# Attention probability pass: value products of two tiles in a row, then the scores of the next two

### What is the reference?

```python
x = x + einsum('bij,bjk->bik', T[steps - 1], x)
x = x + einsum('bnh,boh->bno', x, weight[subjects]) + bias[subjects][:, None]
# attention: queries from seq2, keys and values from x, one extra self score
score_prev = where(mask, einsum('bhqd,bhkd->bhqk', q, k[:, :, :l1]) * SCALE, -inf)
score_self = (q * k_self).sum(-1, keepdims=True) * SCALE
w = softmax(concatenate([score_prev, score_self], -1))
attn = einsum('bhqk,bhkd->bhqd', w[..., :-1], v) + w[..., -1:] * v_self
x = x + attn @ Wo + bo
x = x + einsum('bti,bio->bto', x, W3[cats]) + b3[cats][:, None]
```

### What does the change do?

The scores of the next tiles are no longer made after the products of every tile but after those of the odd tiles only, and then for two tiles. The order of TensorE was V0 S2 V1 S3 V2 S4 V3 S5 V4 S6 V5 S7 V6 M V7 and becomes V0 V1 S2 S3 V2 V3 S4 S5 V4 V5 S6 S7 V6 M V7 (V: value and ones products, S: scores, M: the work ahead of tile 7). No instruction is added or taken away on any engine, and the buffers are the same.

```diff
                         mm.then_inc(probs_used, 1)
-                        if t + 2 < TILES:
+                        if t % 2 and t + 2 < TILES:
+                            prob_scores(t + 1)
                             prob_scores(t + 2)
```

### Where does the old version spend its time?

One profiled execution on the slowest core, in us unless ns is written; L12 is line 12 of the kernel. 1 busy time (PEld: TensorE's weight loads), 2 busy tenths in 40 slices (PEclk: granted clock), 3 DMA queues, 4 the chain that ended last, 5 costly groups with the idle time before them and its releaser, 6 DMA issues.

```text
span 1508.9 us, 19317 instructions
## 1 busy us (share of the span) xinstructions
PE 1437.6 (95%) x6816; PEld 902.3 (60%) x6816; DVE 847.8 (56%) x895; ACT 574.8 (38%) x786; POOL 375.7 (25%) x284
## 2 busy tenths in 40 slices
PE   5999999999999999999999999999999999999988
PEld 4864557556575656755477545674557655575635
DVE  4534775367644675456764457634675357654653
ACT  3224532344423453234531454224532344423433
POOL 1301324123231223221241223402324123231212
PEclk9799999999999999999999999999999999999989
DMA  5331323313232232222323222241223313231220
GB/s 165 97 105 46 80 61 94 90 42 85 72 96 70 54 92 90 84 53 65 92 83 91 53 71 65 88 105 45 77 63 91 91 42 84 64 100 48 51 62 28
DMA packets 75498, 114.53 MB, mean 76 GB/s; under 512 B 19759, under 2 KB 19887, under 8 KB 75464
## 3 DMA queue, kind: packets, MB, share of 16 engines
q1 hardware_dynamic: 75208, 113.82, 27.6%
q10 hardware_dynamic: 256, 0.26, 0.1%
HBM read 55.02 MB, written 8.41 MB: 42 GB/s over the span
## 4 chain that ended last, share of the span: by engine, by line
PE 74%; DVE 16%; issue 4%; ACT 3%; DMA 1%; POOL 1%; DVEq 0%; SPq 0%; ACTq 0%
PE pv L511 17%; PE sc L413 15%; PE gb L332 13%; PE gb L333 12%; PE gb L334 12%; DVE mx L804 5%; DVE x_s L731 2%; PE dn L458 2%; DVE xres L755 2%; DVE den L779 2%; DVE xres L752 2%; ACT num L573 1%; ACT den L572 1%; PE pv L479 1%; DVE x_s L733 1%
## 5 line engine op out<-in xcount | busy, mean ns | idle before, releaser
L804 DVE TENSOR_REDUCE mx<-sc 128x2 f32<-128x1024 f32 x256 | 301.3, 1221 | 361.8 <-PE sc L413 361.6
L616 ACT ACTIVATE probs<-sc 128x1024 f32<-128x1024 f32 x256 | 258.7, 1024 | 280.1 <-PE sc L413 273.2
L511 PE MATMUL pv<-probs,v_sb 128*32 128x512 f32 x1024 | 270.5, 607 | 0.3 <-ACT probs L616 0.3
L515 PE MATMUL dn<-probs,cst 128*32 128x512 f32 x1024 | 270.7, 607 | 0.0
L662 POOL TENSOR_TENSOR wblk<-raw,wblk 128x512 fp32r<-128x512 f32 x96 | 129.6, 1353 | 234.9 <-ACT wblk L548 234.3
L413 PEld LDWEIGHTS sc<-qst,kst 98*128 98x128 f32 x512 | 81.7, 189 | 170.6 <-issue 162.0
L413 PE MATMUL sc<-kst,qst 97*128 97x512 f32 x512 | 179.5, 435 | 2.7 <-DVE mx L804 2.6
L413 PE MATMUL sc<-qst,kst 98*128 98x512 f32 x512 | 177.4, 438 | 2.6 <-DMA qst<-negm 2.6
L413 PEld LDWEIGHTS sc<-kst,qst 97*128 97x128 f32 x512 | 92.0, 190 | 79.1 <-issue 55.6
L669 POOL TENSOR_TENSOR q_lo<-q_f,q_hi 128x512 fp32r<-128x512 f32 x32 | 42.1, 1315 | 267.9 <-ACT q_hi L552 267.9
L779 DVE RECIPROCAL den<-den 128x512 f32<-128x512 f32 x32 | 107.1, 3346 | 0.3
(11 more groups left out here) (124 smaller groups left out, 2745.6 us busy)
## 6 DMA issues: line engine op xcount, KB each, us to landing
raw<-in_w_blk SPq DMA_DIRECT2D x64, 256.0 KB, 2.7
qst<-q_hi SPq DMA_DIRECT2D x256, 64.0 KB
kst<-k_hi SPq DMA_DIRECT2D x256, 64.0 KB
raw<-in_Tt SPq DMA_DIRECT2D x32, 256.0 KB, 3.3
raw<-in_x_blk SPq DMA_DIRECT2D x32, 256.0 KB, 2.6
raw<-in_xT SPq DMA_DIRECT2D x32, 256.0 KB, 2.9
raw<-in_seqT SPq DMA_DIRECT2D x32, 256.0 KB, 2.7
qst<-q_lo SPq DMA_DIRECT2D x128, 64.0 KB
```

The source lines that it names most:

```text
L511: pe.matmul(pv[row:row + DH, :], v_sb[:, c, P * g + row:P * g + row + DH], probs[:, t % 2, j], start=(c == 0), stop=(c == C - 1), tile_pos ...
L515: mm = pe.matmul(dn[row:row + DH, :], ones, probs[:, t % 2, j], start=(c == 0), stop=(c == C - 1), tile_position=(0, row))
L616: act.activation(probs[:, t % 2], sc[t % 2][:, :, :], ACT.Exp, scale=SCALE).then_inc(probs_ready, 1)
L804: dve.tensor_reduce(mx[:, c, h0:h0 + 2], sc[t % 2][:, :, :], AX.X, ALU.max).then_inc(red_ready, 1)
```

### How long did it take before?

| what | value |
|---|---|
| median of 3 runs | 1510.76 us (1510.61 to 1512.16) |
| the profiled execution's span | 1508.9 us |
| TensorE matmul busy | 1437.6 us (95%) |
| VectorE busy | 847.8 us (56%) |
| ScalarE busy | 574.8 us (38%) |
| GpSimd busy | 375.7 us (25%) |
| exponentials of the probability pass (line 616) | 256, mean 1024 ns |
| chain that ended last: TensorE | 74% of the span |
| of it value products (line 511) / scores (line 413) | 17% / 15% |

### Did it help?

Slower: a run takes 4.4% more time than it did.

| | before | after |
|---|---|---|
| median | 1510.68 us | 1577.01 us (1574.58 to 1578.1, 4 runs) |
| ratio | 1 | 1.044, 95% interval 1.0426 to 1.0454 |
| span of the profiled execution | 1508.9 us | 1576.3 us |
| TensorE matmul busy | 1437.6 us (95%) | 1421.2 us (90%) |
| ScalarE busy | 574.8 us | 564.4 us |

What follows compares the result with a forecast made beforehand. TensorE was taken to bound the probability pass; newly exposed exponentials add 2.55 us per pass, 82 us in 32 passes, plus 4 us for the third group's copies: 1511 + 86, or about 1596 us, range 1572 to 1614.

Steps and rivals of the forecast that it cites:

- TensorE bounds the pass and hardly waited before: Probability pass before the change: TensorE bounds it; its value products waited for an exponential once, for 0.3 us.
- other products and the next scores (1.66 us) cover nearly all of the 1.87 us: Old order: other products (1.00 us) and next scores (0.66) nearly cover 1.87 us from scores' start to exponential's result.
- the loop of two tiles, from S4 to S6: TensorE after the change: S4 to S6 waits for two exponentials and takes 4.0 us, against 3.32 for two tiles.
- 2 x 1.02: Two exponentials on ScalarE in the S4 to S6 loop, the second behind the first, counted at 1.02 us each.
- The release of TensorE: In the S4 to S6 loop, between the exponentials and the last products: about 0.1 us, an estimate.
- the exponential of nself: Between S2 and S4 the loop also holds this exponential, 0.62 us, so 4.6 us.
- a pass grows by 2.55 us: Start of V0 to end of V7: 12.6 us before, 15.2 after; 82 us in 32 passes.
- the third group of heads: Its copies put about 0.6 us more between exponentials 4 and 5, 8 times less one: 4 us.
- nothing was won back later: After the longer passes: little is won back later, since the maximum pass hangs on the pass before it.
- fewer alternations would give back 27 us: Rival, TensorE order: 0.28 us per alternation, 27 us won, 1484 us if exponentials stayed hidden; faster by over 0.2%: chance 0.03.

### Why was the prediction right in direction and some 19 us too high?

Here V3 stands for the value and ones products of tile 3, S4 for the scores of tile 4, and M for the piece of other work ahead of V7; a pass is the run over tiles 0 to 7 of one group of heads, 32 times in the kernel.

The change lets TensorE do the products of two tiles in a row and then the scores of the next two. The kernel went from 1510.7 to 1577.0 us, ratio 1.044 (1.0426 to 1.0454). The main cause: behind two tiles of scores TensorE has nothing to do until ScalarE has made their exponentials, and before the change the products of the tile between stood there. The waits of the value products for exponentials grew from 0.3 to 82.5 us in the profiles. With the products made to read another tile, so that they waited for no exponential, the new order took 1482.0 us and the old one 1510.2. So the exposed waits cost 95 us (1577.0 less 1482.0), and the new order gives back 28 us (1510.2 less 1482.0); the difference, 67 us, is what the change cost.

**That TensorE bounds the pass and hardly waited before: right.** Taking the waits out of the old order left its time as it was (ratio 0.9995, 0.9985 to 1.0004).

**That other products and the next scores (1.66 us) cover nearly all of the 1.87 us from the start of a tile's scores to the end of its exponential: they cover all of it.** The tile's own scores stand in those 1.87 us too. In the trace before, a tile's scores start at 655.94, its exponential ends at 657.81 and its products start at 658.26, so 2.32 us were there and 0.45 were to spare.

**That the loop of two tiles, from S4 to S6, becomes 0.85 (scores to the start of the exponential) + 2 x 1.02 (two exponentials) + 0.1 (release) + 1.00 (last products) = 4.0 us: the mechanism right, the size too large.** It measures 3.84 us (S4 at 685.25, S6 at 689.09). The term that was mis-sized is "2 x 1.02". Two exponentials back to back take 1.94 us together, since the second starts 0.92 us after the first and not at its recorded end. The Trainium skill, Perfetto Trace Analysis, section on the per-instruction lifecycle, says that a recorded ScalarE instruction lasts until its writes are acknowledged, and that the next may begin to prefetch when execution ends; this trace agrees, with 0.92 us from start to start at a recorded 1.02. A row of two exponentials with 1.94 us was in the trace before as well, and was not used:

```profile
651.63 1.94 ACT L616 ACTIVATE probs<-sc 128x1024 f32<-128x1024 f32 x2 [7.06 <-PE sc L413]
```

The release of TensorE was put at 0.1 us and took 0.05: 0.85 + 1.94 + 0.05 + 1.00 is the 3.84.

**That the exponential of nself, which ScalarE does between those of tiles 2 and 3, lengthens the loop from S2 to S4 by 0.62, to 4.6 us: right in kind, too large for the same reason.** It adds 0.52 (4.35 us from S2 to S4 against 3.84). With that one instruction moved to where ScalarE idles, the kernel took 1560.2 us, 16.8 less; 32 x 0.52 is 16.6.

**That a pass grows by 2.55 us: 2.00 measured, and 1.77 in the first and the last batch item.** The parts in the middle items are 1.86 for V0 and V1 (1.9 forecast), 4.35 (4.6), 3.84 (4.0), 1.92 from S6 to V6 (2.0) and 2.66 for the rest (the same): 14.6 us against 12.6. In the first and the last item, which stand outside the kernel's loop over the batch items, an exponential starts 0.76 to 0.78 us after its scores, not 0.85, which the prediction had no term for; why it does is not shown.

**That the third group of heads, where ScalarE also does a copy between exponentials 4 and 5, adds 4 us more: right.** Its pass went from 12.62 to 15.14 us, 0.52 more than the others; the term was written for seven of eight, and 7 x 0.52 is 3.6. All 32 passes with their copies are together about 66 us longer, where the spans differ by 67.4: nothing was won back later, where the forecast had said that little would be.

**That fewer alternations would give back 27 us if the exponentials stayed hidden, 0.28 us for each: 28 us between the two orders without waits, but the agreement is partly luck.** Each alternation that goes gives back 0.34 us: a pair costs 2.98 us in place of 3.32: from scores to products it is 1.12 for two tiles against twice 0.66, from products to scores 1.86 for two tiles against twice 1.00. That makes 1.02 us a pass and about 32 us in all; some 4 of them did not reach the measured time, while TensorE's wait for a weight block from GpSimd was 4.6 us longer than in the old order without waits (28.9 against 24.3 us). The Trainium skill, TensorEngine Tiling (Array Packing), Key Properties, says that changing the tiling mode drains TensorE; the products here are 32 columns wide and the scores 128, and the trace agrees in so far as one alternation to and fro costs 0.34 us. That it is the drain that costs this is not shown: the two kinds of matmul differ in their data type too (float32 and float32r), and no run separates the two.

**Joining one pair is not a third of the change.** With only the last pair joined the kernel was 26.4 us slower, not a third of 66. There, too, all of it is exponentials: at the seam between singles and a pair the second tile's products wait as well (V4 to S6 2.26 us in place of 1.86).

### What carries over to other kernels?

In a ring of two engines with two buffers, the work that stands between a tile's production and its use is what hides the other engine; putting like work together takes it away. Before such a reordering, add up for each tile what the consumer has left to do between the two, and set it against the full latency of the other engine: here 1.12 us of scores against 1.92 from the first score to its exponential's release. The saving of the order itself (0.34 us a pair here) is left over only if that comparison comes out the other way; here it gave back 28 of 95 us. Instructions of the second engine that were free between its tiles (the nself exponential, the copies) then lie on the path as well; moving the nself exponential alone won back 16.8 us. No run here tried more buffers.

### What did the runs show of the hardware?

- Back-to-back exponentials of 128 x 1024 start 0.92 us apart though each is recorded with 1.02; smaller ones of 128 x 512, recorded with 0.62, take a slot of 0.52. For these, sums of recorded durations are too high by 0.1 us for each instruction but the last.
- The wait rows understate what a wait costs on TensorE: 82.5 us stand in the profile, while the same order without the waits was 95 us faster. The idle time is counted from the modelled end of the matmul before. After two tiles of scores that is 1.19 us from their start, while the products start after 1.12 us when nothing holds them. In the same way the wait of V3 stands in the rows with 0.36 us, though V2 and V3 together take 2.43 us in place of 1.86.
- ScalarE's exponential reached TensorE quickly: the products start 0.05 to 0.06 us after its recorded end (682.76 to 682.82, 688.04 to 688.09).
- An exponential started 0.84 to 0.85 us after its pair of scores in the passes of the six middle batch items and 0.76 to 0.78 us after it in those of the first and the last item (all but one, where the granted clock was 0.70), which stand outside the loop of the same kernel; what makes the difference is not shown.
- The alternations matter less to TensorE than the waits: 0.34 us for each that goes, about 1.0 us in a pass, against 3.0 us of waits that came in (12.76 us from S2 to the first score after V7 in the changed kernel, 9.74 with the waits gone).
